# Softmax sums from a column of ones beside each head's values, with PSUM banks and one VectorE step reordered

## What was changed

Three things. First, each head's values get a 65th column of ones in `v` and `v_block`, so the matmul that weighs the values also yields the sum of the weights; the outputs lie 86 columns apart over s0, s1 and the first 352 columns of g0 (six heads per bank), `sum_weights` goes away, and the reciprocal reads the sums from PSUM after the weighing. Second, banks change: query chunk 0 goes to g2 (was g1), query chunk 1 to f0, the gates' bank (was g2), and the turned queries of chunk 0 to g1 (was g0); the keys of the last attention's first tile swap g0 and g1. Third, VectorE rotates key chunk 3 directly behind chunk 2, ahead of the sum of chunk 3's squares. Where the table of banks stands, `"o"` for chunk 2, `"g2"` for 3, `"o"` for 4 and `"g2"` for 5 stay.

```diff
--- before.py
+++ after.py
@@ -42,6 +42,9 @@
 HID_CHUNKS = [P, P, HID - 2 * P]
 SLOTS = DEPTH * TILES
 CHUNK = 512
+SEEN = E + 1
+SIDE = PAIRS * SEEN
+APART = 86
 QUERIES = T // HALVES + 1
 PARTS = PAIRS * TILES
 LN_EPS = 1e-5
@@ -96,9 +99,9 @@
         products, qk, square = sb("products", [P, 4, 2, CHUNK]), sb("qk", [P, 4, CHUNK]), sb("square", [P, 4, CHUNK])
         norm2, guarded2, rnorm = sb("norm2", [P, 2, 4, 8, 2]), sb("guarded2", [P, 2, 4, 8]), sb("rnorm", [P, 2, 4, 8])
         qT, kT = sb("qT", [P, PAIRS, P]), sb("kT", [P, PAIRS, W + T])
-        v, v_block = sb("v", [P, 2, INNER]), sb("v_block", [P, 2, WINDOWS, INNER])
+        v, v_block = sb("v", [P, 2, 2 * SIDE]), sb("v_block", [P, 2, WINDOWS, 2 * SIDE])
         top, probs = sb("top", [P, 2, H]), sb("probs", [P, 2, 2 * CHUNK])
-        total, rtotal = sb("total", [P, 2, H]), sb("rtotal", [P, 2, H])
+        rtotal = sb("rtotal", [P, 2, H])
         pT, o_rows, oT = sb("pT", [P, PAIRS, P]), sb("o_rows", [P, INNER]), sb("oT", [P, PAIRS, P])
         key_squares, key_scale = sb("key_squares", [P, 2, CHUNK]), sb("key_scale", [P, TILES, H])
         cent2, rstd, center_w = (sb(n, [P, P]) for n in ("cent2", "rstd", "center_w"))
@@ -132,8 +135,8 @@
         L.update({n: late2[:, k * T // 2:(k + 1) * T // 2] for k, n in enumerate(names[16:])})
 
 
-        ps_s = ctx.enter_context(nc.psum_tensor("ps_s", [P, 2 * CHUNK], F32))
-        ps_gg = ctx.enter_context(nc.psum_tensor("ps_gg", [P, 3 * CHUNK], F32))
+        ps_sg = ctx.enter_context(nc.psum_tensor("ps_sg", [P, 5 * CHUNK], F32))
+        ps_s, ps_gg = ps_sg[:, 0:2 * CHUNK], ps_sg[:, 2 * CHUNK:5 * CHUNK]
         ps_o = ctx.enter_context(nc.psum_tensor("ps_o", [P, CHUNK], F32))
         ps_f = ctx.enter_context(nc.psum_tensor("ps_f", [P, 2 * CHUNK], F32))
         bank = {f"g{k}": ps_gg[:, k * CHUNK:(k + 1) * CHUNK] for k in range(3)}
@@ -142,18 +145,19 @@
 
 
         CENTERED = ("o", "o", "s0", "s0")
-        PROJECTS, TURNS = ("g1", "g2", "o", "g2", "o", "g2"), ("g0", "o", "o", "g1")
+        PROJECTS, TURNS = ("g2", "f0", "o", "g2", "o", "g2"), ("g1", "o", "o", "g1")
         PROBS, OUTPUTS = ("g2", "g0"), ("g1", "g0")
         FIRST = ("g1", "s0", "o", "g2", "s1", "g0")
         turn_bank, prob_bank, output_bank = ([bank[n] for n in uses] for uses in (TURNS, PROBS, OUTPUTS))
+        key_bank = lambda t, g: f"g{g if t else 1 - g}"
         bank_of = lambda s, c: bank[(PROJECTS if s else FIRST)[c]]
 
 
         D = {n: sem("d_" + n) for n in "start cols consts last stored".split()}
         qks_in, tail_in, v_in = ([sem(f"d_{n}{k}") for k in range(2)] for n in ("qks", "tail", "v"))
         S = {n: sem(n) for n in (
-            "set_up floor_done constants_done decayed gamma_done m_mm drive_done scanned m_mixed ln_mean ln_cent ln_sq ln_var ln_logged ln_rstd xa_ready x_in_done "
-            "split_high split_low table_done scored top_done subtracted exp_done total_done rtotal_done "
+            "set_up ones_beside floor_done constants_done decayed gamma_done m_mm drive_done scanned m_mixed ln_mean ln_cent ln_sq ln_var ln_logged ln_rstd xa_ready x_in_done "
+            "split_high split_low table_done scored top_done subtracted exp_done rtotal_done "
             "o_scaled attended centered squared_c var_done var_logged rstd_done normed shift_kept bias_done gates_done values_done gelu_done gated_done down_done out_done "
             "a_mixed a_normed both_logged a_rms a_scaled "
             "n_mm n_sq n_norm2 n_logged n_rnorm k_scaled n_kept v1_mm v1_kept blended "
@@ -170,6 +174,10 @@
 
         def heads(ap, e=E):
             return ap.rearrange("p (h e) -> p h e", e=e)
+
+        def weighed_heads(rows, h, n=1, lo=0, hi=SEEN):
+
+            return ps_sg[rows, APART * h:APART * (h + n)].rearrange("p (h e) -> p h e", e=APART)[:, :, lo:hi]
 
         def tile_of(t, lead=0):
             return slice(lead + P * t, lead + P * t + P)
@@ -263,14 +271,16 @@
                 scales(1)
                 sp.wait_ge(S["set_up"], 10)
                 for z in range(2):
-                    rows, other = slice(E * z, E * z + E), slice((1 - z) * CHUNK, (2 - z) * CHUNK)
+                    rows, other = slice(E * z, E * z + E), slice((1 - z) * SIDE, (2 - z) * SIDE)
                     sp.dma_start(v_block[rows, 1, :, other], v_block[rows, 0, :, other]).then_inc(D["stored"], 16)
                 def window_values(s):
 
                     t, dst = s % TILES, v_block[:, s % 2]
                     after(sp, weighed[1], s - 1)
                     for z in range(2):
-                        part = slice(z * CHUNK, (z + 1) * CHUNK)
+                        part = slice(z * SIDE, (z + 1) * SIDE)
+                        if s == 0 and z == 0:
+                            sp.wait_ge(S["ones_beside"], 1)
                         sp.wait_ge(v_kept[z], s + 1)
                         for w in range(WINDOWS):
                             if w:
@@ -411,12 +421,14 @@
                     if g == 0:
                         pe.wait_ge(v_in[s % 2], 16 * v_dmas(s))
                         claim("s", S["o_scaled"], s + 1)
-                    values = v_block[:, s % 2].rearrange("p w (z j e) -> p w j z e", z=2, e=E)
+                    else:
+                        reader["g0"] = (S["o_scaled"], s + 1)
+                    values = v_block[:, s % 2].rearrange("p w (z j e) -> p w j z e", z=2, e=SEEN)
                     for pair in range(4 * g, 4 * g + 4):
                         n = 1 if s % 2 and pair < IN_HALVES else 2
                         for z in range(0, 2, n):
                             for w in range(WINDOWS):
-                                last = nc.tensor.matmul(heads(ps_s[W * w:W * w + W, P * pair + E * z:P * pair + E * (z + n)]), pT[:, pair, W * w:W * w + W], values[:, w, pair, z:z + n, :],
+                                last = nc.tensor.matmul(weighed_heads(slice(W * w, W * w + W), 2 * pair + z, n), pT[:, pair, W * w:W * w + W], values[:, w, pair, z:z + n, :],
                                                         start=True, stop=True, tile_position=(0, W * w), skip_group_check=True)
                     last.then_inc(weighed[g], 1)
 
@@ -490,7 +502,7 @@
                         for c in range(6):
                             pe.wait_ge(wqkv_in[c], 16 * (DEPTH + 1))
                     pe.wait_ge(S["a_scaled"], t + 1)
-                    b = claim(f"g{g}", S["n_kept"], 2 * t + g + 1)
+                    b = claim(key_bank(t, g), S["n_kept"], 2 * t + g + 1)
                     for k in range(4):
                         lo = INNER + (4 * g + k) * P
                         last = nc.tensor.matmul(b[:, k * P:(k + 1) * P], raw[:, lo:lo + P], scaled_x[:, tile_of(t, 1)], start=True, stop=True, skip_group_check=True)
@@ -777,7 +789,7 @@
                     for n in (s - 2, s - 1):
                         if n >= 0:
                             act.wait_ge(v_in[n % 2], 16 * v_dmas(n))
-                    nc.scalar.activation(v[:, s % 2, z * CHUNK:(z + 1) * CHUNK], bank_of(s, 4 + z), ACT.Copy).then_inc(v_kept[z], 1)
+                    nc.scalar.activation(heads(v[:, s % 2, z * SIDE:(z + 1) * SIDE], SEEN)[:, :, 0:E], heads(bank_of(s, 4 + z)), ACT.Copy).then_inc(v_kept[z], 1)
 
                 def keep_turned(s, c):
                     t, four = s % TILES, slice(4 * (c % 2), 4 * (c % 2) + 4)
@@ -831,7 +843,7 @@
                 def square_keys(t, g):
                     act.wait_ge(S["n_mm"], 2 * t + g + 1)
                     after(act, S["n_norm2"], 2 * t + g - 1)
-                    nc.scalar.activation(key_squares[:, g, :], bank[f"g{g}"], ACT.Square).then_inc(S["n_sq"], 1)
+                    nc.scalar.activation(key_squares[:, g, :], bank[key_bank(t, g)], ACT.Square).then_inc(S["n_sq"], 1)
 
                 def keep_values1(t, g):
                     act.wait_ge(S["v1_mm"], 2 * t + g + 1)
@@ -995,6 +1007,7 @@
             def _(dve):
 
                 def set_up():
+                    nc.vector.memset(v[:, :, :].rearrange("p a (j e) -> p a j e", e=SEEN)[:, :, :, E:SEEN], 1.0).then_inc(S["ones_beside"], 1)
                     nc.vector.memset(norm2[:, :, :, :, 1:2], NORM_MIN ** 2).then_inc(S["floor_done"], 1)
                     nc.vector.memset(pair_ones[:, :], 0.0).then_inc(S["constants_done"], 1)
                     dve.wait_ge(S["constants_done"], 1)
@@ -1099,20 +1112,16 @@
                     nc.vector.tensor_tensor(dst, ps_s[:, :].rearrange("p (z j k) -> p z j k", z=2, k=2 * W),
                                             top[:, s % 2, :].rearrange("p (z j) -> p z j", z=2).unsqueeze(3).to_broadcast([P, 2, PAIRS, 2 * W]), ALU.subtract).then_inc(S["subtracted"], 1)
 
-                def sum_weights(s):
-                    dve.wait_ge(S["exp_done"], s + 1)
-                    nc.vector.tensor_reduce(total[:, s % 2, :], heads(probs[:, s % 2, :]), AX_X, ALU.add).then_inc(S["total_done"], 1)
-
                 def invert_totals(s):
```

(13 more changed lines are left out.)

## What the kernel has to compute

```python
def local_attention(q, k, v):
    ...
    sim = jnp.einsum('bhwie,bhwje->bhwij', bq, bk2) * QK_SCALE
    sim = jnp.where(mask, -jnp.finfo(sim.dtype).max, sim)
    attn = jax.nn.softmax(sim, -1)
    out = jnp.einsum('bhwij,bhwje->bhwie', attn, bv2)
    return out.reshape(b, h, n, d)

def attn_layer(x, Wqkv, qs, ksc, Wo):
    q, k, v = jnp.split(x @ Wqkv, 3, -1)      # then split into heads
    q = l2norm(q) * qs
    k = l2norm(k) * ksc
    q = q * cos * scale + rotate_half(q) * sin * scale
    k = k * cos * inv + rotate_half(k) * sin * inv
    out = local_attention(q, k, v)
    return out @ Wo

def ffn_layer(x, g, bln, W1, b1, W2, b2):
    xn = (x - mu) / jnp.sqrt(var + 1e-05) * g + bln
    a, gate = jnp.split(xn @ W1 + b1, 2, -1)
    return a * jax.nn.gelu(gate, approximate=False) @ W2 + b2

for i in range(6):
    x = attn_layer(shift_tokens(x), ...) + x
    x = ffn_layer(shift_tokens(x), ...) + x
```

## Where the time went without the edit

| | |
|---|---|
| device time, median of 3 runs | 525.84 us (524.59 to 527.02) |
| profiled execution: its own time, span of its slowest core | 528.78 us, 526.6 us |
| TensorE matmul busy | 491.2 us (93%) |
| TensorE weight load busy | 420.7 us (80%) |
| VectorE busy | 409.0 us (78%) |
| ScalarE busy | 424.8 us (81%) |
| GpSimd busy | 309.2 us (59%) |
| mean granted TensorE clock, 8 cores | 0.974 to 0.986 |

### Its profile

The page is one execution under the profiler, slowest core; times in us unless marked ns, Lnnn a source line. Parts: engine busy times, 40 slices in busy tenths (PEclk is TensorE's granted clock), DMA queues, the critical chain, the costliest instruction groups (busy, mean ns, idle before and its releaser), DMA issues.

```text
span 526.6 us, 20025 instructions; the slowest of 8 cores (521.6 to 526.6 us)
## 1 busy us (share of the span) xinstructions
PE 491.2 (93%) x7966; PEld 420.7 (80%) x7966; DVE 409.0 (78%) x721; ACT 424.8 (81%) x918; POOL 309.2 (59%) x288
## 2 busy tenths in 40 slices
PE   4758799999999999999999999999999898989995
PEld 1546698999989999898998999989998786845554
DVE  3777599899998999988999899998999644443343
ACT  3455489888988889988899888998888776699995
POOL 5665487855797559885588765896755100006640
PEclk9959899999999999999999999999999998989999
DMA  6935433334554333453334543335532200000000
GB/s 166 213 95 136 112 86 102 92 108 109 85 124 124 109 98 82 125 151 85 112 71 120 154 115 88 80 100 155 141 98 57 69 3 1 1 2 1 0 2 10
DMA packets 28283, 47.14 MB, mean 90 GB/s; under 512 B 5152, under 2 KB 7072, under 8 KB 28192
## 3 DMA queue, kind: packets, MB, share of 16 engines
q1 hardware_dynamic: 28192, 45.87, 34.4%
HBM read 20.29 MB, written 0.13 MB: 39 GB/s over the span
## 4 chain that ended last, share of the span: by engine, by line
PE 29%; POOL 29%; issue 29%; ACT 5%; DVE 4%; DMA 2%; SPq 1%; POOLq 0%; ACTq 0%; DVEq 0%
POOL qk L1373 14%; POOL qk L1379 8%; POOL w_split L1353 6%; DMA raw<-in_wqkv 2%; PE ps_s L545 2%; PE ps_s L419 2%; PE ps_f L460 2%; PE ps_o L557 2%; PE ps_f L437 2%; POOL table L1366 2%; PE ps_s L395 2%; PE ps_gg L557 1%; PE ps_gg L545 1%; PE ps_gg L496 1%; PE ps_gg L334 1%
## 5 line engine op out<-in xcount | busy, mean ns | idle before, releaser
L1373 POOL TENSOR_TENSOR qk<-products 128x512 f32<-128x512 f32 x96 | 122.4, 1286 | 69.2 <-DVE xs_low L1019 67.2
L1379 POOL TENSOR_TENSOR qk<-qk,rnorm 128x512 f32<-128x512 f32 x96 | 98.4, 1044 | 39.0 <-ACT rnorm L762 35.7
L1071 DVE TENSOR_TENSOR products<-ps_gg,table 128x1024 f32<-128x1024 f32 x71 | 85.0, 1216 | 2.1 <-ACT square L753 1.7
L711 ACT ACT_TABLE_LOAD x53 | 68.0, 1283 | 1.7 <-PEq L1493 0.7
L1392 POOL TENSOR_TENSOR v_block<-v_block 128x514 f32<-128x514 f32 x21 | 24.3, 1155 | 74.3 <-ACT v_block L886 73.2
L1077 DVE TENSOR_REDUCE norm<-square 128x8 f32<-128x512 f32 x96 | 62.9, 676 | 0.9 <-ACT square L753 0.8
L1353 POOL TENSOR_TENSOR w_split<-raw,w_split 128x512 fp32r<-128x512 f32 x36 | 46.1, 1283 | 10.3 <-ACT w_split L735 10.3
L332 PE MATMUL ps_gg<-w_split,xs_high 128*128 128x512 f32 (+1 forms) x139 | 50.5, 363 | 0.7 <-issue 0.6
L753 ACT ACTIVATE square<-ps_gg 128x512 f32<-128x512 f32 x71 | 42.2, 594 | 7.7 <-PE ps_gg L334 7.7
L437 PE MATMUL ps_f<-oT,tail 128*128 128x128 f32 x384 | 48.3, 280 | 0.0
L419 PE MATMUL ps_s<-v_block,pT 128*32 128x128 f32 (+1 forms) x1824 | 47.3, 257 | 0.0
(11 more groups left out here) (246 smaller groups left out, 1264.6 us busy)
## 6 DMA issues: line engine op xcount, KB each, us to landing
v_block<-v SPq DMA_DIRECT2D x144, 128.0 KB, 2.4
raw<-in_wqkv SPq DMA_DIRECT2D x42, 256.0 KB, 4.6
tail<-in_tail SPq DMA_DIRECT2D x24, 272.0 KB, 4.5
v_block<-v SPq DMA_DIRECT2D x84, 64.0 KB, 2.0
v_block<-v_block SPq DMA_DIRECT2D x2, 512.0 KB, 9.7
qks<-in_qks SPq DMA_DIRECT2D x6, 128.0 KB, 5.7
tail<-in_last SPq DMA_DIRECT2D x4, 176.0 KB, 3.4
rope<-in_rope SPq DMA_DIRECT2D x1, 512.0 KB, 7.6
```

What stands on the lines that cost most here:

```text
L711: nc.scalar.preload_act_table_set(name)
L1071: nc.vector.tensor_tensor(products[:, c, :, :].rearrange("p k (h e) -> p k h e", e=E), heads(bank_of(s, c)).unsqueeze(1).to_broadcast([P, ...
L1373: nc.gpsimd.tensor_tensor(split(qk[:, c, :]), split(products[:, c, 0, :]), split(products[:, c, 1, :])[:, :, ::-1, :], ALU.add).then_inc(a ...
L1379: nc.gpsimd.tensor_tensor(part, part, rnorm[:, s % 2, c, :].unsqueeze(2).to_broadcast([P, 8, E]), ALU.mult).then_inc(scaled[c], 1)
```

## A guess before measuring

The prediction took TensorE to bound the layers. It summed 525.8 + 0.7 (longer weighing rows) + 0.5 (query chunk 0's waits) - 0.5 (slots in which VectorE ran late) to about 526.5 us, range 521.5 to 531.

## Measured

The edit cost 1.5% of the run time.

The changed kernel takes 534.61 us (533.93 to 535.99, 4 runs), the kernel before 526.43 us (524.59 to 527.61, 4 runs). The ratio is 1.0147, 95% interval 1.0112 to 1.0182: slower by 1.5%, about 8 us. All ratios leave out executions in which one die showed a lower clock; of the runs told here these are two of seven of one experiment (547.66 and 558.26 us, VectorE's order alone).

The account below looks back on a forecast made before the run.

Parts of the forecast that it names:

- TensorE bounds the six layers: In a steady stretch of the layers TensorE is busy 59.43 of 60.00 us, at the full granted clock.
- freeing VectorE brings nothing by itself: Ahead of the layer norm's scaling: the 1.21 us per slot taken from VectorE becomes longer idle, not an earlier rotation.
- rows of 65 columns instead of 64 in the weighing cost 0.7 us: In the weighing matmuls: the longer rows cost 1/64 of 43.2 us, 0.7 us.
- the later scaling of the outputs is absorbed: Behind rstd on VectorE: the moved reciprocal of 0.25 us starts the outputs' scaling about 0.3 us later, without lengthening the kernel.
- just in time behind VectorE's rotation of key chunk 3: In each slot: the rotation ends at 234.83, query chunk 0 starts at 234.95, about 0.1 us to spare.
- 0.5 us for such waits: Query chunk 0 waiting for chunk 3's rotation: 0 to 0.05 us in 22 slots, up to 1 us; 0.5 in the sum.
- took off 0.5 us for slots in which VectorE ran late: A deduction in the sum for slots in which VectorE ran late: minus 0.5 us.
- the banks matter more: In the PSUM banks: query chunk 0's move to key chunk 3's bank matters more than VectorE's longer chain behind rstd.
- strongest case for a slower kernel: Query chunk 0 waits 0.2 us for the rotation in all 22 slots: 4.4 us more, 531 us; slower had chance 0.28.

## Review

### Why the prediction missed the loss

**The main cause, which the prediction did not have.** The changed kernel takes 1.5% longer (534.6 against 526.4 us), mainly because query chunk 1, the second 512 columns of the queries' projection, was put into the PSUM bank in which the feed-forward gates are made, so that it must wait for the Gelu that reads them. A layer has four slots, one for each tile of 128 tokens; in the first of them the Gelu needs a new hidden bias, and VectorE, whose order the same change altered, now computes that bias behind chunk 3's rotation, the sum of its squares and the reciprocal instead of ahead of the rotation. TensorE then waits: the six layers' first slots grew from 16.08 to 16.91 us, 5.0 us in all, while the others stayed at 16.1. Moving the bias alone back ahead of the squares' sum and the reciprocal, nothing else, brought the ratio to the kernel before from 1.0147 down to 1.0052 and those slots to 16.24 us. The banks and the order without the column of ones still lost 1.0%, with the slots at 16.78 us; the order alone, with the old banks, lost 0.5%, with the slots at 16.26 us.

**That TensorE bounds the six layers, and that freeing VectorE brings nothing by itself: right.** VectorE's busy time fell by 28 us, its idle time ahead of the layer norm's scaling rose from 10.6 to 42.5 us, and no kind of slot got shorter (16.13 and 16.12 us for the ordinary ones).

**That rows of 65 columns instead of 64 in the weighing cost 0.7 us: borne out as busy time.** The weighing's matmuls went from 47.3 to 47.9 us busy. Whether the time grew by that much is not shown: the ordinary slots took 16.07 and 16.11 us in the mean of all eight cores, and single cores differ by as much.

**That the later scaling of the outputs is absorbed: right in ordinary slots, not everywhere.** There it starts 0.31 us later behind the queries' transposes (1.00 against 0.69 us) and the slots keep their length. But with the banks and the order changed and no column of ones, a layer's first slots took 16.78 us instead of 16.91, 0.8 us for six; the reciprocal of 0.25 us, which now stands ahead of the bias, is the likely reason, though no run moved it alone. And behind the last slot a product of the last attention's keys waits 0.7 us for the scaling, because the weighed values now also fill part of its bank.

**That query chunk 0 (the first 512 columns) would come just in time behind VectorE's rotation of key chunk 3, whose bank it now shares: right, and it was the wrong place to look.** In an ordinary slot the rotation ends at 187.92 and the chunk starts at 188.13, 0.2 us later and without a wait (a margin of 0.2 us and not the predicted 0.1, as the two rotations start 1.13 us apart, less than the 1.22 us that one takes), with the same 0.36 us behind the preceding transposes as in the kernel before (186.11 to 186.47). The sum had 0.5 us for such waits and took off 0.5 us for slots in which VectorE ran late; no run shows either. The danger was real: with the rotation put back behind the bias, the chunk waited, ordinary slots took 16.59 us instead of 16.12 and the kernel 539.0 us.

**The step that failed: "the banks matter more" was followed for one of the two moved chunks.** The prediction checked chunk 0's new bank against chunk 3's rotation and never checked chunk 1's against the Gelu: its sum of 526.5 us has no term for that wait, which measured 5.0 us in the six slots. An ordinary slot doesn't show it: in the changed kernel the Gelu ends there at 188.41 (187.54 + 0.87), ahead of chunk 1 at 188.91. The fault shows only in a layer's first slot. In the kernel before, such a slot had the bias at 202.20, waiting for the gates, and the Gelu done at 203.38; adding the rotation of 1.21 us ahead of it gives about 204.6, past the 203.70 at which chunk 1 started there. That is an estimate of 0.9 us six times, 5.3 us, and all of its numbers stood in the trace before the change. The prediction's strongest case for a slower kernel, 531 us by a wait of 0.2 us of chunk 0 in every slot, named the wrong chunk and the wrong slots; that it lies nearer to the measured 534.6 us than the forecast is luck.

**What stays open.** The whole difference is 7.7 us by the ratio (5.9 to 9.6). From the first to the last layer's slots the traces show 5.4 us of it on the slowest cores and 6.1 us in the mean of all eight, which is inside the interval. With the bias put ahead the kernel is still 0.5% slower than before, 2.7 us (0.8 to 4.7); here the mean of all cores shows 1.6 us in that stretch, about 0.8 us in the six slots and 0.6 us in the keys' wait. Changing VectorE's order alone, with the old banks, cost 0.5% as well, and no run tells by which wait. The rest lies ahead of or behind that stretch, or in the noise: there the cores of one execution differ by more (the first slot starts at 64.3 to 68.2 us on the cores of the changed kernel, and their spans differ by up to 5.7 us, with mean granted clocks of 0.974 to 0.985).

### What to carry to other kernels

When work moves to another buffer, write down for each new user who reads the buffer before it and when that reader ends, and do it for every kind of iteration: the first of a group, the last, the drain. A stage that does nothing in three iterations of four is invisible in an average and in the one slot that was looked at. And when an instruction is moved ahead in an in-order engine's list, everything that it overtakes can become late by its duration (the bias and the Gelu here by 0.9 to 1.0 us, behind a rotation of 1.21 us and a reciprocal of 0.25 us); look for who waits for each of those, the small ones too (here a bias of 0.2 us).

The Trainium skill, Perfetto Trace Analysis, section Optimization Strategy, says to find the gaps on the engine that bounds the regime and the semaphore that each waits on, then to make that dependency start sooner; the trace agrees, since the six gaps of 0.7 us, 4.4 us in all, named the Gelu, and starting its bias 0.75 us sooner took most of them away.

### What the runs showed of the hardware

The reciprocal of 16 elements per partition costs as much from PSUM, where its inputs lie 86 columns apart over three banks, as from a packed tile in SBUF: 247 ns against 253 ns. The scaling of the outputs from the spread layout took 1,225 ns, against 1,213 ns from the packed one (in the kernel before, 60 to 420 us). And 65-column heads (130 columns in one matmul) leave the mean duration of the weighing's matmuls at 257 ns, with 47.3 and 47.9 us busy in all.
